# Last tile, pooling and expert choice in another order; one final softmax update; first layers of all experts loaded ahead; four banks

### Which function is being tuned?

```python
# last lines of the graph update
update = jnp.concatenate((node_tokens, agg), axis=-1) @ Wu.T + bu
out = node_tokens + jax.nn.gelu(update, approximate=False)
# then a layer norm with gamma and beta, and the residual sum: x

def _L1_ffn_ref(x, attn_w, attn_b, gate_w, gate_b, w1, b1, w2, b2):   # x: layer norm, (1, 1250, 512)
    scores = x @ attn_w + attn_b
    aw = jax.nn.softmax(scores, axis=1)                # over all nodes
    pooled = jnp.sum(x * aw, axis=1)
    gates = jax.nn.softmax(pooled @ gate_w + gate_b, axis=-1)
    _, idx = jax.lax.top_k(gates, K)                   # 2 of 8 experts, for all nodes
    mask = jnp.sum(jax.nn.one_hot(idx, E, dtype=gates.dtype), axis=-2)
    g = gates * mask
    g = g / (jnp.sum(g, axis=-1, keepdims=True) + 1e-09)
    h = jax.nn.gelu(jnp.einsum('bsd,edh->ebsh', x, w1) + b1[:, None, None, :], approximate=False)
    eo = jax.nn.gelu(jnp.einsum('ebsh,eho->ebso', h, w2) + b2[:, None, None, :], approximate=False)
    return jnp.einsum('ebso,be->bso', eo, g)
```

### What was edited?

ScalarE forms two of the last tiles' normalized rows, and the exponentials of the group before no longer precede the GELU of the last tile. The attention score is a dot of the rows before normalization, corrected by mean and spread, on VectorE alone; GpSimd's product is gone. The last four tiles are one group of the softmax, and the maximum over the rows is turned and spread before that group is pooled. The first layers of all eight experts are loaded once the last neighbour sums are done; ScalarE and VectorE read the chosen numbers and split the layers from there, a quarter at a time. The second layers are split after the hidden work of the first pair. The hidden products take four banks in turn, and wait for the GELU that read the bank instead of the low part.

```diff
+    HB = 4
+    SOFT = [(2 * g, 2 * g + 2) for g in range(NP - 2)] + [(NT - 4, NT)]
+    NS = len(SOFT)
...
+        def chosen_weights(e, f):
+            return all1[:, ds(e, 1), :, f % HT * 128:(f % HT + 1) * 128].rearrange("p a c f -> p (a c) f")
+
+        def expert(eng, j):
+            eng.wait_ge(s_ch, j + 1)
+            return eng.value_load(chosen[0:1, j:j + 1], min_val=0, max_val=EX - 1)
...
             sp.wait_ge(s_sum, NT)
+            for e in range(EX):
+                sp.dma_start(all1[:, e, :, :], w1[e].rearrange("(c p) f -> p c f", p=128)).then_inc(s_all, 16)
...
-                sp.wait_ge(s_ch, j + 1)
-                e = sp.value_load(chosen[0:1, j:j + 1], min_val=0, max_val=EX - 1)
+                e = expert(sp, j)
...
-                sp.dma_start(piece(j, 2), w1[ds(e, 1)].rearrange("a (c p) f -> p (a c) f", p=128)).then_inc(s_vin[j], 16)
...
+                sp.dma_start(piece(j, 2), w2[ds(e, 1)].rearrange("a (c p) f -> p (a c) f", p=128)).then_inc(s_vin[j], 16)
...
-            for t in range(NT):
-                pool.wait_ge(s_xa, t + 1)
-                if t >= 2:
-                    pool.wait_ge(s_soft, t - 1)
-                pool.tensor_tensor(xw[:, t % 2, :], x[:, t, :], aw[:, :], ALU.mult).then_inc(s_xw, 1)
...
-            pe.wait_ge(s_acc, NG)
...
+            pe.wait_ge(s_neg, NS)
+            pe.transpose(banks[0:1, 2, 0:P], run[:, 1, NS - 1:NS], ident[:P, :P]).then_inc(s_mt, 1)
...
+            pe.wait_ge(s_acc, NS)
...
                     if i == 0:
-                        pe.wait_ge(s_vl, 1 + f // HT)
-                    if m >= 2:
-                        pe.wait_ge(s_hl, m - 1)
-                    product(pe, banks[:, 2 + m % 2, 0:2 * P], v1, xt,
+                        pe.wait_ge(s_vl, 1 + f)
+                    if m >= HB:
+                        pe.wait_ge(s_f, m - HB + 1)
+                    product(pe, banks[:, 2 + m % HB, 0:2 * P], v1, xt,
...
+                act.activation(soft[:, 1, a:b], soft[:, 0, a:b], ACT.Exp, bias=least)
+                act.activation(run[:, 3, g:g + 1], run[:, 1, g - 1:g] if g else least, ACT.Exp, bias=least,
+                               scale=-1.0).then_inc(s_ex, 1)
...
+            def final_rows(t):
+                act.wait_ge(s_nmr, t + 1)
+                act.activation(x[:, t, :], y[:, t, :], ACT.Identity, bias=nmr[:, t:t + 1],
+                               scale=rstd5[:, t:t + 1]).then_inc(s_xa, 1)
...
                 if t == NT - 1:
                     norm4.root(act, NG - 2)
-                    norm5.root(act, NG - 2)
-                if t >= 3 and t % 2:
+                    final_rows(NT - 4)
+                    final_rows(NT - 3)
+                elif t >= 3 and t % 2:
                     exps((t - 3) // 2)
...
+            norm5.root(act, NG - 2)
             norm4.root(act, NG - 1)
+            final_rows(NT - 2)
             norm5.root(act, NG - 1)
-            exps(NG - 2)
...
+            exps(NS - 1)
+            act.wait_ge(s_mb, 1)
+            act.activation(wcol[:, :], banks[:P, 2, 128:129], ACT.Exp, bias=run[:, 2, 0:1]).then_inc(s_wc, 1)
             pooled_high(0)
...
-            for n in range(len(PIECES)):
-                act.wait_ge(s_vin[n], 16 * TOP if n == 2 * TOP else 16)
-                act.copy(piece(n, 0), piece(n, 2)).then_inc(s_vh, 1)
+            act.wait_ge(s_all, 16 * EX)
+            for f in range(FT):
+                if f % HT == 0:
+                    e = expert(act, f // HT)
+                act.copy(hidden_weights(0, f), chosen_weights(e, f)).then_inc(s_vh, 1)
...
             hidden(0)
+            for n in range(TOP + 1):
+                act.wait_ge(s_vin[n], 16 * TOP if n == TOP else 16)
+                act.copy(piece(n, 0), piece(n, 2)).then_inc(s_vh, 1)
...
-            def score(g):
-                a, b = GROUPS[g]
+            def dots(t):
+                dve.wait_ge(s_ln, NT_ln(min(t // 2, NP - 1) + (t == NT - 1), t, 1))
+                soft_link(dve.scalar_tensor_tensor(xw[:, :], y[:, t, :], 1.0, aw[:, :], ALU.mult, ALU.mult,
+                                                   accum_out=soft[:, 2, t:t + 1]))
+
+            def scales(g):
+                c = slice(*GROUPS[g])
                 norm5.second(dve, g)
-                for t in range(a, b):
-                    dve.wait_ge(s_ln, NT_ln(g, t, 1))
-                    dve.tensor_scalar(x[:, t, :], y[:, t, :], mean5[:, t:t + 1], rstd5[:, t:t + 1], ALU.subtract,
-                                      ALU.mult).then_inc(s_xa, 1)
-                for t in range(a, b):
-                    dve.wait_ge(s_xw, t + 1)
-                    soft_link(dve.tensor_reduce(soft[:, 2, t:t + 1], xw[:, t % 2, :], AX.X, ALU.add))
...
-                        link(dve.tensor_reduce(run[:, 5, g:g + 1], soft[:, 0, a:b], AX.X, ALU.max))
...
-                    link(dve.tensor_tensor(run[:, 0, 0:1], run[:, 0, 0:1], most, ALU.max))
...
+                soft_link(dve.tensor_tensor(nmr[:, c], mean5[:, c], rstd5[:, c], ALU.mult))
+                dve.tensor_scalar(nmr[:, c], nmr[:, c], -1.0, None, ALU.mult).then_inc(s_nmr, GROUPS[g][1] - GROUPS[g][0])
+
+            def final_rows(t):
+                dve.tensor_scalar(x[:, t, :], y[:, t, :], rstd5[:, t:t + 1], nmr[:, t:t + 1], ALU.mult,
+                                  ALU.add).then_inc(s_xa, 1)
+
+            def scores(g):
+                c = slice(*SOFT[g])
+                dve.wait_ge(s_nmr, SOFT[g][1])
+                soft_link(dve.tensor_tensor(soft[:, 0, c], soft[:, 2, c], rstd5[:, c], ALU.mult))
+                soft_link(dve.scalar_tensor_tensor(soft[:, 0, c], nmr[:, c], saw[:, :], soft[:, 0, c], ALU.mult, ALU.add))
+                soft_link(dve.tensor_scalar(soft[:, 0, c], soft[:, 0, c], ab[:, :], None, ALU.add))
+                run_link(dve.tensor_reduce(run[:, 5, g:g + 1], soft[:, 0, c], AX.X, ALU.max))
+                dve.scalar_tensor_tensor(run[:, 1, g:g + 1], run[:, 5, g:g + 1], -1.0, run[:, 1, g - 1:g] if g else huge[:, :],
+                                         ALU.mult, ALU.min).then_inc(s_neg, 1)
...
-                a, b = GROUPS[g]
+                a, b = SOFT[g]
...
                     if t == NT - 1:
                         norm4.first(dve, NG - 2)
-                    if g >= 0:
-                        score(g)
+                        scales(NP - 2)
+                    elif g >= 0:
+                        scales(g)
+                        for n in range(t - 3, t - 1):
...
                 if t == NT - 1:
                     layer(NG - 2)
-                if t % 2 and g >= 0:
-                    maximum(g)
+                    dots(NT - 2)
+                elif t % 2 and g >= 0:
+                    scores(g)
                 if t + 2 < NT:
                     average(t + 2)
-                if t % 2 and g >= 0:
+                if t % 2 and 0 <= g < NP - 2:
                     pool_rows(g)
...
+                if t == NT - 2:
+                    dots(NT - 4)
+                    dots(NT - 3)
...
-            score(NG - 2)
+            scales(NG - 2)
             layer(NG - 1)
-            maximum(NG - 2)
-            pool_rows(NG - 2)
-            score(NG - 1)
-            maximum(NG - 1)
-            pool_rows(NG - 1)
+            dots(NT - 1)
+            scales(NG - 1)
+            scores(NS - 1)
+            dve.wait_ge(s_xa, NT - 1)
+            final_rows(NT - 1)
+            dve.wait_ge(s_neg, NS)
+            dve.tensor_scalar(run[:, 2, 0:1], run[:, 1, NS - 1:NS], -1.0, None, ALU.mult)
+            dve.wait_ge(s_mt, 1)
+            dve.tensor_reduce(r0[:, 0:1], banks[0:1, 2, 0:P], AX.X, ALU.min).then_inc(s_mr, 1)
...
-            for n in range(len(PIECES)):
-                dve.wait_ge(s_vh, n + 1)
-                dve.tensor_tensor(piece(n, 1), piece(n, 2), piece(n, 0).bitcast(F32), ALU.subtract).then_inc(s_vl, 1)
+            for f in range(FT):
+                if f % HT == 0:
+                    e = expert(dve, f // HT)
+                dve.wait_ge(s_vh, f + 1)
+                dve.tensor_tensor(hidden_weights(1, f), chosen_weights(e, f), hidden_weights(0, f).bitcast(F32),
+                                  ALU.subtract).then_inc(s_vl, 1)
...
+            for n in range(TOP + 1):
+                dve.wait_ge(s_vh, FT + n + 1)
+                dve.tensor_tensor(piece(n, 1), piece(n, 2), piece(n, 0).bitcast(F32), ALU.subtract).then_inc(s_vl, 1)
```

More of the change, by code:

```diff
@@ L2019, in graph_phase @@
         tot = sb("tot", [128, 1], F32)
+        nmr = sb("nmr", [P, NT], F32)
+        saw = sb("saw", [P, 1], F32)
+        huge = sb("huge", [P, 1], F32)
         norm4 = PairStats(k, sb, "st4", x, mean4, rstd4, groups=GROUPS)
@@ L2032, in graph_phase @@
         xnt = [work(f"xnt{a}", [128, 2, KT, P], F32R) for a in range(2)]
-        og, xw = (work(nm, [P, 2, D], F32) for nm in ("og", "xw"))
+        og = work("og", [P, 2, D], F32)
+        xw = work("xw", [P, D], F32)
         tmp = work("tmp", [P, D], F32)
@@ L2036, in graph_phase @@
```

(101 more changed lines are left out.)

### What did one profiled run look like?

One profiled execution on the slowest core, in us unless ns is written; L12 is line 12 of the kernel. 1 busy time (PEld: TensorE's weight loads), 2 busy tenths in 40 slices (PEclk: granted clock), 3 DMA queues, 4 the chain that ended last, 5 costly groups with the idle time before them and its releaser, 6 DMA issues. The chain is left out here.

```text
span 1544.9 us, 29170 instructions
## 1 busy us (share of the span) xinstructions
PE 1382.3 (89%) x10530; PEld 1014.6 (66%) x10530; DVE 926.8 (60%) x2212; ACT 587.4 (38%) x900; POOL 115.1 (7%) x104
## 2 busy tenths in 40 slices
PE   4889989999999999989997999995999999992587
PEld 1455555555666666668886788884888777772565
DVE  5876666675467877776476443432766834666332
ACT  1111111111289999935333133320444333442332
POOL 0000000000010000033502500000000030101000
PEclk9999999999999999999998999998999999996699
DMA  8978777786440000020041000002101121100101
GB/s 252 313 265 254 258 253 247 255 284 233 143 126 2 2 2 2 3 75 1 1 167 55 1 1 1 1 1 54 34 1 62 37 75 43 35 1 0 55 27 41
DMA packets 87203, 141.54 MB, mean 92 GB/s; under 512 B 21690, under 2 KB 23226, under 8 KB 87082
## 3 DMA queue, kind: packets, MB, share of 16 engines
q1 hardware_dynamic: 81926, 127.81, 25.3%
q10 hardware_dynamic: 5156, 12.08, 2.5%
HBM read 131.62 MB, written 8.24 MB: 91 GB/s over the span
## 5 line engine op out<-in xcount | busy, mean ns | idle before, releaser
L386 PE MATMUL banks<-raw,oh_d 128*64 128x512 f32 (+1 forms) x720 | 191.0, 606 | 32.6 <-DMA raw<-in_edge_attr_dram 32.6
L300 DVE TENSOR_SCALAR oh_s<-iota_s,src_f 128x1250 bf16<-128x1250 f16 x360 | 195.3, 543 | 0.6 <-issue 0.5
L298 DVE TENSOR_SCALAR oh_d<-iota_s,dst_f 128x64 f32<-128x64 f16 x360 | 90.1, 250 | 102.8 <-PE banks L386 71.6
L381 PEld LDWEIGHTS banks<-oh_s,oh_d 128*64 128x64 bf16 (+1 forms) x1080 | 66.0, 112 | 123.5 <-issue 108.8
L381 PE MATMUL banks<-oh_s,oh_d 128*64 128x418 bf16 (+1 forms) x1080 | 130.9, 347 | 12.4 <-DVE oh_s L300 12.4
L1071 DVE SCALAR_TENSOR_TENSOR er<-er,counts 125x500 f32<-125x500 f32 x160 | 101.1, 675 | 40.8 <-ACT er L1058 39.3
L1045 ACT ACTIVATE er<-banks,five 125x1000 f32<-125x1000 f32 x100 | 109.1, 1091 | 21.9 <-PE banks L991 19.5
L1058 ACT ACTIVATE er<-er,five 125x1000 f32<-125x1000 f32 x100 | 112.3, 1124 | 0.0
L1004 PE MATMUL banks<-er,vs 125*32 125x250 f32 x1600 | 104.4, 378 | 1.5 <-DVE er L1071 1.5
L386 PEld LDWEIGHTS banks<-raw,oh_d 128*64 128x64 f32 (+1 forms) x720 | 51.2, 137 | 56.7 <-issue 42.1
L587 PE MATMUL banks<-moe_v2h,moe_ht 128*125 128x512 f32 x240 | 82.6, 420 | 0.0
(11 more groups left out here) (500 smaller groups left out, 3417.8 us busy)
## 6 DMA issues: line engine op xcount, KB each, us to landing
raw<-in_edge_attr_dram SPq DMA_DIRECT2D x360, 256.0 KB, 5.9
edge_counts<-cst ACTq DMA_DIRECT2D x5, 610.4 KB
gn_cin<-edge_counts SPq DMA_DIRECT2D x10, 305.2 KB
rows_x<-in_x_dram ACTq DMA_DIRECT2D x10, 250.0 KB
edge_sums<-es ACTq DMA_DIRECT2D x10, 250.0 KB
gn_ein<-edge_sums SPq DMA_DIRECT2D x10, 250.0 KB
out_dram<-rows_z SPq DMA_DIRECT2D x10, 250.0 KB
mix_wkl_raw<-in_mix_wqkv_dram SPq DMA_DIRECT2D x4, 512.0 KB, 13.4
```

Source lines behind the costliest of these rows:

```text
L298: dve.tensor_scalar(oh_d[:, c, 0:hi - lo], iota_s[:, t * P + lo:t * P + hi], dst_f[:, ds(g, 1)], None, ALU.is_equal)
L300: dve.tensor_scalar(oh_s[:, c, 0:N], iota_s[:, 0:N], src_f[:, ds(g, 1)], None, ALU.is_equal).then_inc(s_oh[c], 8)
L381: pe.matmul(banks[lo:hi, 4 * s + b, 0:SW], oh_db[:, 2 * j + w, 0:hi - lo], oh_s[:, 2 * j + w, b * SW:(b + 1) * SW], start=start, stop=stop ...
L386: ins = pe.matmul(banks[lo:hi, 4 * s + 3, :], oh_d[:, 2 * j + w, 0:hi - lo], raw[:, NS * half + 2 * j + w, :], start=start, stop=stop, ski ...
```

### What were the times without the change?

| | before |
|---|---|
| time, median of 3 runs | 1545.25 us (1542.12 to 1549.62) |
| profiled execution, own time | 1546.76 us |
| its span | 1544.9 us |
| TensorE busy | 1382.3 us, 89% |
| VectorE busy | 926.8 us, 60% |
| ScalarE busy | 587.4 us, 38% |
| GpSimd busy | 115.1 us, 7% |

### Faster or slower?

Change in run time: -2.8%.

The changed kernel takes 1504.6 us (median of 4 runs, 1501.9 to 1505.4) against 1547.4 us for the kernel before on the same chip. The ratio is 0.972, with a 95% interval of 0.969 to 0.976. The change saves 43 us.

The account below looks back on a forecast made before the run. Behind the last graph update one chain of small steps was taken to set the time, TensorE having hardly a gap before it. Savings of 8 + 5.5 + 2.5 + 12 + 7 = 35 us gave 1510; predicted 1511 us, range 1504 to 1520.

Parts of the forecast that it names:

- the split of the second layers: Up to the first output product: waiting for this split was much of the 28 us; splitting after the first hidden tiles' work helps save 12.
- two banks: Hidden products: waiting for two banks was the other part of the 28 us; four banks let them run in line.
- Eight hidden products up to the first output product: Two slow and six fast products in line take 16 us in place of 28: 12 us saved.
- The later stages: Three later hidden stages behind the first output product lose two waits of 1.2 us each: 7 us together.
- The last tile's addition: VectorE's addition of the last tile's GELU comes at about 1397, not 1404.9: 8 us saved.
- From there to the first hidden product: Last addition to first hidden product, 32 us before: 5.5 us saved in products and softmax, 2.5 us in loading and splitting weights.
- strongest way to not faster: Loading eight experts' 4.2 MB after 1373.2: at a third of the rate, landing around 1460, nothing is won, about 1548 us.
- the likelier trouble: TensorE staying at the lower clock costs 5 to 8 us; called more likely than the slow load, no chance given.

### Why the time fell, and where the prediction was right and wrong

The forecast was 1511 us, with a range of 1504 to 1520, and the measured 1504.6 us lies just inside its lower edge. It named the right places, gave only part of the reason for the largest of them, and sized that one too low.

The main cause is a wait of TensorE in the hidden products of the experts, which take turns between the banks in which TensorE leaves its sums. Before, with two banks, the product in one bank started only when the low part of the product two before had been written by VectorE. ScalarE writes the high part that this needs behind the GELU of the next product, so each such product waited for the GELU, the copy and the subtraction that followed its neighbour. The trace has 17.2 us in eleven such waits: ten of 1.3 to 1.4 us and one of 4.0 us. The changed kernel waits for the GELU that reads the bank. With this one line changed in the kernel before, the time fell from 1547.0 to 1527.1 us, ratio 0.986. With the old wait and two banks put into the changed kernel, it rose from 1504.6 to 1526.1 us; with two banks and the new wait it took 1503.8 us. So about half of the 43 us are this wait, shown from both sides.

The step that the forecast had only in part: it laid these waits to "the split of the second layers" and to "two banks", and the cure to four banks. The split stands behind one wait of the eleven, the longest. In the kernel before, ScalarE splits the second layers and loads its table ahead of the first GELU, and the third product starts at 1445.33 (chain of waits: start us, us, what):

```profile
1441.36 0.94 ACT gn_vbh L2357
1442.32 1.28 ACT L2367
1443.62 0.83 ACT gn_hf L2367 x2
...
1444.77 0.43 DVE gn_ht L2603
```

Two banks are not the reason by themselves. With two banks and the new wait the changed kernel was as fast as with four; the second two banks bridge only the time in which ScalarE is busy with its table and the second layers, 2.4 us by the trace, of which 1.9 are waits. Splitting the second layers first, with four banks, made the stage 0.3 us longer, less than it varies from one trace to the next. Whether four banks would have done without the new wait was not run. The trace of the changed kernel says that they would: the low part of the first product was written by 1425.95, and the fourth product ended only as its GELU began, at 1427.50, so the fifth, the first to take a bank again, would have found its low part ready:

```profile
1425.53 0.42 DVE L2641 TENSOR_TENSOR gn_ht<-gn_hf,gn_ht 128x250 fp32r<-128x250 f32 x1 [3.77 <-ACT gn_ht L2395]
...
1427.50 0.47 ACT L2390 ACTIVATE gn_hf<-banks,gn_b 128x250 f32<-128x250 f32 x1 [0.65 <-PE banks L587]
```

So either half of this part of the change would probably have ended the waits, and only the new wait is shown to. The Trainium skill (Perfetto Trace Analysis, Optimizing Tensor Performance, Matmuls) says that independent groups should rotate through banks so that the reading of one overlaps the products of the next. The traces agree, with the addition that two banks were a rotation already, and that the wait had undone it.

The sizes, stage by stage:

- Eight hidden products up to the first output product: 12 us were forecast, 14.4 came (28.2 to 13.8). The forecast took two products at the lower clock level and six at the upper, 16 us; the eight took 12.96. (The forecast's 16 us also left out 0.86 us of transposes that stand in this stage.) One lone product took 2.9 us at the lower level and 1.66 at the upper, but in one line at the upper level a product takes 1.45 (5.81 for four). The granted clock of the stage went from 0.70 to 0.88, so part of the gain is clock. In the kernel before, it had reached the upper level at 1440, fell while TensorE stood in its wait of 4.0 us, and stayed at the lower level until 1457, through the next three products (us; busy time of PE, PEld, DVE, ACT and POOL; granted clock; DMA share; GB/s):

```profile
1440.00:1443.00 3.00, 1.36 (x12) 1.15 (x10) 3.00 (x4) 2.98 (x4) 0.00 (x0) 1.00 0.00 0
1444.00:1457.00 13.00, 8.88 (x38) 8.40 (x39) 1.70 (x5) 2.71 (x9) 0.00 (x0) 0.50 0.00 1
```

  With the wait changed alone in the kernel before, the clock of the stage was 0.78. With the old wait and two banks put into the changed kernel it was 0.91, though the short waits were back. So waits of 1.4 us did not by themselves hold the clock down there; in the kernel before it did fall behind two of them, in the stage behind the first output product, which had 0.91.
- The later stages: 7 us were forecast from two waits of 1.2 us in each of three, 10.5 came (79.8 to 69.3). The waits were there, but the products also shrink by about 0.5 us a stage when they run in line, and in the first of these stages one product had run at the lower level, 2.92 us.
- The last tile's addition: 8 us were forecast, 7.8 came. Leaving the fourth pair to the last softmax group is 4.3 us of it, of which 1.6 are paid back by the longer last pooling: with the softmax in pairs the kernel took 1508.7 us, and its trace was 2.7 us later at the first pooled product. The rest is VectorE's scoring of the fourth pair, where it had waited for GpSimd's products: by the trace, the layer norm of the ninth tile starts at 1393.6 and not at 1397.4. ScalarE forms the normalized rows of three of the last four tiles, not of two.
- From there to the first hidden product: 8 us were forecast, 9.0 came, 6.0 in the softmax and the pooling, and 3.0 in the choice and the weights. Of the 16.8 us saved up to the first hidden product the runs set apart only the 2.7 us of the softmax group and the 2.1 us of the load ahead. The rest, the dots and rows in their new places and the split by quarters, is read from the traces, and no run takes it apart.
- Loading the first layers of all experts ahead is part of these 3.0. With the load put back behind the choice the kernel took 1503.4 us, no measurable difference, and by the trace 2.4 us, 2.1 of them ahead of the first hidden product. It is a small part of the result, for 3.1 MB more to read (134.76 MB against 131.62 MB).

The forecast's strongest way to not faster, that the 4.2 MB of first layers crawl in, did not come. They started at 1373.3, as the forecast had it, and were in before 1390. While they moved, TensorE stayed at full clock with hardly a gap, as the window of the changed kernel shows (us; busy time of PE, PEld, DVE, ACT and POOL; granted clock; DMA share; GB/s):

```profile
1374.00:1388.00 14.00, 13.79 (x63) 10.07 (x61) 10.07 (x24) 6.38 (x10) 0.00 (x0) 1.00 0.94 300
```

Nor did the lower clock cost the 5 to 8 us that the forecast named as the likelier trouble: the 12.96 us of the eight hidden products are 1.4 us more than eight times 1.45.

### What carries over to other kernels?

When a buffer is handed back, wait for the instruction that reads it last, not for the end of the chain that its contents pass through. Look at the program order of the engine that does the releasing: a step that stands behind the next product's step there turns two buffers into one. And before a rotation is made deeper, change the wait alone; here it was one line and nearly half of the gain.

### What did the runs show of the hardware?

- Eight loads of 512 KB issued one after the other moved at 347 to 374 GB/s in the slices of 2 us from 1376 to 1386, where the four loads of this size behind the choice had reached at most 269 GB/s before, in a slice of 3 us. The Trainium skill (DMA: Bandwidth & Descriptors, Specifications) gives about 358 GB/s as the HBM limit of one core; four of the five slices lie up to 3% below it, and the first, at 374 GB/s, lies above it.
- A layer of weights picked by a number that VectorE has just written, read into a register by ScalarE and used as an address on the core, was being copied 1.08 us after the cast of that number began (1415.70 to 1416.78). By way of the sync engine and a transfer it had been 4.9 us (1429.56 to 1434.49).
